# Moving square sums, a softmax guard and one MLP tile in a step-planned transformer kernel

## The chip, the cores and the metric

The kernel runs on one Trainium2 chip, on 8 cores. Each core computes one of the eight sequences of the batch, with no exchange between the cores. The metric is the device time of the slowest core in microseconds.

## The reference

The input is x of shape (8, 2048, 1024). The first block is attention with 16 heads of 64, with rotary positions, then a residual and a layer norm. The second block has two layers. Each has attention in windows of 512 tokens (8 heads, unit-length queries and keys, xpos rotation) and a gated MLP of hidden size 2730, with half of the channels shifted by one token before each part. A residual and a layer norm close it.

```
q = _split_heads(x @ wq_w + wq_b); k = ...; v = ...
q, k = _rope(q, k)
attn = softmax(einsum('bhqd,bhkd->bhqk', q, k) * scale)
x = _layernorm(x + (attn @ v) @ wo_w + wo_b)
for l in range(DEPTH): x = _layer(x, ...)      # windowed attention, then
    # h = layernorm(shift_token(x)) @ w1 + b1; a, g = split(h); x = x + (a * gelu(g)) @ w2 + b2
```

## The kernel before

Every engine's program is written out from one plan (class `Plan`). The plan is a list of steps, and each engine walks the same list and issues its own part of each step. A step of the first block's attention is one unit: one key tile of 128 tokens against a chunk of 512 queries, for one pair of heads. On TensorE it holds, in this order, two score matmuls (L1056, L1057) into banks 0 to 3, some "job" matmuls, and the two value matmuls (L1119) of the unit two steps earlier, which gather in banks 4 and 5. ScalarE takes one exponential per unit (L1522). There are 8 pairs of heads, 4 chunks per pair and 16 steps per chunk (kt = 0 to 15). At a chunk's seam the values of the third step wait for VectorE to copy banks 4 and 5 out (L1289), so step kt = 2 has no value matmuls and kt = 3 has twice as many.

Jobs are pieces of other work that fill TensorE. They use banks 6 and 7. While pair p is attended, the queries and keys of pair p + 1 are projected: jobs K and Q, 8 matmuls of 512 columns each (L1162), four of each kind. Each is evicted by three VectorE operations (L1453, L1454, L1456) and added and squared on GpSimd (L892, L897). Job s (one matmul, L1169) sums the squares, and a maximum over it is taken on VectorE (L1459). From the eight maxima of a pair comes a guard, the bias of the exponential, so that it can't overflow. Its entry G1 in the plan holds the products and maxima on VectorE (L1317 to L1324) and the square root by two ScalarE activations (L1571, L1573). Entry G2 is the bias on VectorE (L1327). The first exponential of a pair waits for its guard. Job V (8 matmuls, L1154) projects values; twelve such tiles are left for the first three pairs.

In the last pair the jobs are W (output projection, 8 matmuls, L1175, evicted at L1463 and L1465) and X (transposes of the normed rows, L1190, evicted at L1471 and L1473). In the two layers they are k, q, v (L1203, L1199), o (4 matmuls, L1209, evicted at L1481 with a statistic at L1484) and h (8 transposes, evicted by ScalarE at L1622).

`push` puts jobs into a queue. `step` takes matmuls from it, `mm` at a time, and `bank` names the bank. In the narrow phases it alternates between 6 and 7. A job's first matmul waits until the job before it in the same bank has been evicted. The list `left` holds, by the plan, from which step a bank is free; only K, Q, s and V jobs look at it. In `pairs` the jobs of a pair are spread evenly over a given number of steps (60 of 64; 42 of 48 where three chunks of pair 6 run).

At the end of each layer the MLP begins while the last four row tiles (12 to 15) are still to be normed. Nine MLP tiles (`first`) are set between their output projection, their layer norm (statistics L1389, L1393, then L1407, L1411) and their transposes h. A tile is 16 matmuls (L1242), a gelu on ScalarE (L1595) and a product on VectorE (L1350).

Queues that matter beside these: SyncE carries the row tiles in and out, and in the layers it writes each row tile out and reads half of it back one row shifted; GpSimd's queue carries the weights.

## Time and profile before

| what | us |
|---|---|
| median of 3 runs | 2444.74 |
| lowest and highest of them | 2296.75, 2567.76 |
| profiled execution | 2300.41 |
| its span on the slowest core (core 2) | 2298.9 |
| spans of the eight cores | 2281.3 to 2298.9 |
| busy: PE (matmul), DVE, ACT, POOL | 2064.6, 1134.9, 1124.9, 679.1 |

Times count from the first instruction. PE is TensorE, DVE is VectorE, ACT is ScalarE, POOL is GpSimd, SP is SyncE. The attention of the first block runs from about 90 us to 760 us, the first layer from there to about 1500 us with its MLP, and the second layer after it. A duration of a matmul includes its way through the array, so two that follow each other overlap, and the time from start to start says what one costs. The granted clock is TensorE's, as a share of 2.4 GHz.

### The profile page before, as it was taken

The page shows a single profiled execution, that of the slowest core. Times are in us where ns is not written, and L with a number is a line of the kernel's source. Part 1 is how long each engine was busy: PE and PEld are TensorE (multiplying, and loading weights), DVE is VectorE, ACT ScalarE, POOL GpSimd, SP SyncE. Part 2 cuts the span into 40 slices and gives each one's busy share as a digit, 9 for nine tenths or more (in the row PEclk, how much of TensorE's full clock was granted, in tenths as well). Part 3 has the DMA queues.
Part 4 walks back from the last instruction along what each step waited for, and adds up shares of the span by engine and source line. Part 5 has one row for each costly group of instructions (what it writes and reads, how often), then busy time and mean ns, then how long its engine had stood idle before and what let it go on. Part 6 is the DMA issues. An engine that isn't in the chain of part 4 may idle for free.

```text
span 2298.9 us, 33402 instructions; the slowest of 8 cores (2281.3 to 2298.9 us)
## 1 busy us (share of the span) xinstructions
PE 2064.6 (90%) x10119; PEld 849.7 (37%) x10320; DVE 1134.9 (49%) x1759; ACT 1124.9 (49%) x1340; POOL 679.1 (30%) x558
## 2 busy tenths in 40 slices
PE   5999999989889778888899999997788889999998
PEld 2323222222223333333444444443333344444443
DVE  5565566555747756776322221115677742222354
ACT  2488889888777247675312211215667532212100
POOL 3243244433434564420110002226442011000453
PEclk9999999999999889999999999999998999999999
DMA  8200010300103240234562214423024356221343
GB/s 226 38 10 1 10 29 19 65 10 1 50 25 111 95 153 28 87 109 145 117 112 37 37 19 109 139 86 117 28 84 111 133 127 116 37 37 19 126 159 128
DMA packets 51929, 177.68 MB, mean 77 GB/s; under 512 B 6704, under 2 KB 7088, under 8 KB 49584
## 3 DMA queue, kind: packets, MB, share of 16 engines
q1 hardware_dynamic: 36640, 124.15, 15.4%
q0 software_dynamic: 15120, 51.39, 13.1%
q8 instruction: 93, 1.52, 0.3%
q14 instruction: 76, 0.62, 0.1%
HBM read 184.95 MB, written 41.95 MB: 99 GB/s over the span
## 4 chain that ended last, share of the span: by engine, by line
PE 71%; DVE 10%; issue 7%; ACT 5%; DMA 3%; POOL 2%; SPq 1%; DVEq 0%; ACTq 0%; POOLq 0%
PE PS L1242 24%; PE PS L1257 13%; PE PS L1119 8%; PE PS L1056 6%; PE PS L1162 5%; PE PS L1154 2%; PE PS L1175 2%; PE PS L1203 2%; PE PS L1199 2%; PE PS L1209 1%; PE PS L1131 1%; DMA spill_x<-ARENA 1%; ACT ARENA L1522 1%; DMA ARENA<-x 1%; DVE ARENA L1431 1%
## 5 line engine op out<-in xcount | busy, mean ns | idle before, releaser
L1522 ACT ACTIVATE ARENA<-PS,gbias 128x1024 bf16<-128x1024 f32 x512 | 552.1, 1114 | 98.8 <-PE PS L1057 97.5
L1242 PE MATMUL PS<-ARENA 128*128 128x512 bf16 x2634 | 586.4, 382 | 6.1 <-DVE ARENA L1350 3.1
L1242 PEld LDWEIGHTS PS<-ARENA 128*128 128x128 bf16 x2688 | 264.6, 99 | 324.0 <-issue 13.7
L1595 ACT ACTIVATE ARENA<-PS,b_s 128x512 f32<-128x512 f32 x168 | 115.2, 687 | 465.0 <-PE PS L1242 464.9
L1350 DVE SCALAR_TENSOR_TENSOR ARENA<-PS,b_s,ARENA 128x512 bf16<-128x512 f32 x168 | 126.1, 750 | 429.6 <-ACT ARENA L1595 429.4
L1119 PE MATMUL PS<-ARENA 128*128 128x512 bf16 x1002 | 302.9, 387 | 13.1 <-ACT ARENA L1522 8.1
L1257 PE MATMUL PS<-ARENA 128*128 128x512 bf16 x1379 | 306.1, 382 | 5.9 <-DVE ARENA L1344 4.4
L1056 PE MATMUL PS<-ARENA 64*128 64x512 bf16 x512 | 200.5, 392 | 13.7 <-ACT ARENA L1522 11.3
L1057 PE MATMUL PS<-ARENA 64*128 64x512 bf16 x512 | 201.2, 393 | 0.0
L1257 PEld LDWEIGHTS PS<-ARENA 128*128 128x128 bf16 x1408 | 137.8, 98 | 170.2 <-issue 9.7
L950 POOL DMA_DIRECT2D ARENA<-l_w x36 | 19.0, 528 | 579.2 <-PE PS L1242 578.3
L1533 ACT ACTIVATE ARENA<-PS,lbias 128x1024 bf16<-128x1024 f32 x144 | 154.6, 1084 | 55.7 <-PE PS L1074 55.5
L892 POOL TENSOR_TENSOR ARENA<-ARENA 128x512 bf16<-128x512 f32 x64 | 83.2, 1300 | 319.5 <-DVE ARENA L1456 319.5
L1162 PE MATMUL PS<-ARENA 128*128 128x512 bf16 x490 | 152.9, 391 | 5.8 <-DVE ARENA L1439 2.2
L1289 DVE COPY ARENA<-PS 128x1024 f32<-128x1024 f32 x64 | 78.2, 1221 | 151.1 <-PE PS L1119 114.4
L1203 PE MATMUL PS<-ARENA 128*128 128x512 bf16 x496 | 131.2, 396 | 22.5 <-DVE ARENA L1431 14.7
L909 POOL TENSOR_TENSOR ARENA<-ARENA 128x512 f32<-128x512 f32 x64 | 87.4, 1365 | 212.3 <-DVE ARENA L1431 210.8
L1356 DVE TENSOR_TENSOR ARENA<-PS,ARENA 128x1024 f32<-128x1024 f32 x32 | 39.2, 1225 | 206.8 <-PE PS L1257 189.4
L1056 PEld LDWEIGHTS PS<-ARENA 64*128 64x128 bf16 x512 | 47.5, 93 | 233.8 <-issue 233.7
L1119 PEld LDWEIGHTS PS<-ARENA 128*128 128x128 bf16 x1024 | 90.9, 98 | 115.8 <-issue 42.5
L1311 DVE RECIPROCAL ARENA<-ARENA 128x128 f32<-128x128 f32 x128 | 111.9, 918 | 2.2
L1577 ACT ACTIVATE rstd<-mv,eps_s 128x1 f32<-128x1 f32 x64 | 18.6, 291 | 188.5 <-DVE mv L1393 188.4
(125 smaller groups left out, 2579.7 us busy)
## 6 DMA issues: line engine op xcount, KB each, us to landing
ARENA<-spill_x SPq DMA_DIRECT2D x80, 512.0 KB, 4.1
spill_x<-ARENA SPq DMA_DIRECT2D x64, 512.0 KB, 2.6
ARENA<-l_w POOLq DMA_DIRECT2D x44, 512.0 KB, 5.2
ARENA<-x SPq DMA_DIRECT2D x32, 512.0 KB, 6.7
ARENA<-l_w POOLq DMA_DIRECT2D x44, 256.0 KB, 8.1
ARENA<-xpos SPq DMA_DIRECT2D x8, 1024.0 KB, 7.4
ARENA<-spill_x SPq DMA_DIRECT2D x32, 256.0 KB, 2.8
out<-ARENA SPq DMA_DIRECT2D x16, 512.0 KB, 2.8
```

The source lines that it names most:

```text
L1056: e.matmul(S[:, 0:512], kt[0:64, i * 128:(i + 1) * 128], q[0:64, :], start=True, stop=True)
L1057: e.matmul(S[:, 512:1024], kt[64:128, i * 128:(i + 1) * 128], q[64:128, :], start=True, stop=True).then_inc(s.T_qk, 1)
L1119: k = e.matmul(bank(4 + h), m.V[a][i][:, 64 * h:64 * h + 128], P[:, h * 512:(h + 1) * 512], start=first, stop=final)
L1162: k = e.matmul(out, m.WQK[a % 2][:, c * 256 + col:c * 256 + col + 128], m.XW[b][:, c, :], start=c == 0, stop=c == 7)
L1203: k = e.matmul(out, m.LQK[:, col:col + 128], m.XW[a][:, c, :], start=c == 0, stop=c == 7)
L1242: k = e.matmul(bank(2 * p + ag), m.W1[cc % 4][:, c * 256 + ag * 128:c * 256 + ag * 128 + 128], m.XW[b][:, c, :], start=c == 0, stop=c == 7)
L1257: k = e.matmul(bank(2 * (t % 3) + h), m.H2[t // 4][cc][:, (t % 4) * 128:(t % 4 + 1) * 128], m.W2[:, cc * D + h * 512:cc * D + (h + 1) * 51 ...
L1311: e.reciprocal(r, r).then_inc(s.V_rc, 1)
L1350: e.scalar_tensor_tensor(m.H2[b][cc], bank(2 * mlp_pair(i)[0]), b1c[:, cc:cc + 1], m.GL[i % 3], ALU.add, ALU.mult).then_inc(s.V_h2, 1)
L1522: e.activation(exps(u), bank(2 * (u % 2), 2), AF.Exp, bias=gbias[a % 2][:, b:b + 1], scale=GSCALE).then_inc(s.S_exp, 1)
L1533: e.activation(exps(u).rearrange("p (h t) -> p h t", h=2)[:, :, 0:width], bank(2 * (u % 2), 2).rearrange("p (h t) -> p h t", h=2)[:, :, 0: ...
L1595: e.activation(m.GL[i % 3], bank(2 * mlp_pair(i)[0] + 1), AF.Gelu, bias=b1c[:, NHC + cc:NHC + cc + 1]).then_inc(s.S_gel, 1)
```

## The change

The order of jobs and the place of some entries change; no operation is added or taken away.

1. Each square sum s is queued right behind its own K or Q job, and is taken at the earliest six steps after that job ended (`squared`). While a K or Q job is open in one bank, a ready s may go into the other bank in the middle of it. The jobs are renumbered afterwards by when they end (`renumber`).
2. The bank is now the one that is free earlier by `left`, with 6 on a tie, and `left` is set when a job ends rather than at the end of the step.
3. The guard's ScalarE part becomes an entry of its own, GA, at step +4 after the last s (before: with G1 at +1). G2 goes to +6 (before: +3).
4. A pair's jobs are spread over 60 steps in pairs 0 to 2, 48 steps in pairs 3 to 5, and 36 steps in pair 6 (before: 60, 60, 42). Step kt = 2 of each chunk takes two job matmuls more, up to five. V tiles go behind the third and the eighth projection instead of in front.
5. The MLP tile (3, 0) moves from the later list into the group around the last transposes, and one tile more runs before the layer norm of row tiles 12 to 15.

```diff
-PAIR_JOBS = [("K", 0), ("K", 1), ("K", 2), ("s", 4), ("K", 3), ("s", 5), ("Q", 0), ("s", 6), ("Q", 1), ("s", 7),
-             ("Q", 2), ("s", 0), ("Q", 3), ("s", 1), ("s", 2), ("s", 3)]
     def bank(self, job):
-        return 13 - max(6, self.banks[-1]) if self.banks else 6
+        return 6 if self.left.get(6, -2) <= self.left.get(7, -2) else 7
     def step(...):
+        if self.open is not None and qk is not None and not self.wide:
+            other = 13 - self.banks[self.open[0]]
+            i = next((i for i, (_, job) in enumerate(self.queue) if job[0] == "s" and self.squared(job)), None)
+            if i is not None and self.left.get(other, -2) + 1 <= now:
+                s.segs.append((len(self.jobs), 0, 1))
+                s.done.append(len(self.jobs))
+                self.jobs.append(self.queue.pop(i)[1])
+                self.banks.append(other)
+                self.left[other] = now + 1
+                mm -= 1
...
-                i = next((i for i, (ready, _) in enumerate(self.queue) if ready <= now), None)
+                i = next((i for i, (ready, job) in enumerate(self.queue) if ready <= now and self.squared(job)), None)
...
+                self.left[self.banks[g]] = now + (2 if self.jobs[g][0] in "KQ" else 1)
...
-            self.left[self.banks[g]] = now + (2 if self.jobs[g][0] in "KQ" else 1)
+    def squared(self, job):
+        kind, l, a, b = job
+        if kind != "s" or a == 0:
+            return True
+        return self.ended.get(("K", 0, a, b - 4) if b >= 4 else ("Q", 0, a, b), self.now()) + 6 <= self.now()
     def follow(...):
             self.later[now + 1].append(("G1", 0, a))
-            self.later[now + 3].append(("G2", 0, a))
+            self.later[now + (4 if a else 1)].append(("GA", 0, a))
+            self.later[now + (6 if a else 3)].append(("G2", 0, a))
     def attention(self):
+        tiles = iter(range(4, NT))
+        for p in range(NP - 1):
+            for c in range(8):
+                kind, c4 = ("K", c) if c < 4 else ("Q", c - 4)
+                self.push(kind, 0, p + 1, c4)
+                self.push("s", 0, p + 1, c4 + (4 if kind == "K" else 0))
+                if p < 3 and c in (2, 7):
+                    for _ in range(2):
+                        self.push("V", 0, next(tiles), 1)
+            if p < NP - 2:
+                self.pairs([(p, j) for j in range(4)], 48 if p > 2 else 60)
+        self.pairs([(6, 0), (6, 1), (6, 2)], 36)
     def pairs(...):
-            want = min(total, -(-total * (s + 1) // steps))
-            self.step(min(most, want - given), qk=u)
+            want = min(total, -(-total * (s + 1) // steps) + (2 if kt == 2 else 0))
+            self.step(min(5 if kt == 2 else 3, want - given), qk=u)
     def layer(...):
-        for cc, b in first[2:4]:
+        for cc, b in first[2:5]:
...
-        for k, (cc, b) in enumerate(first[4:]):
+        for k, (cc, b) in enumerate(first[5:] + [(3, 0)]):
...
-        rest = [(cc, 3) for cc in range(3)] + [(cc, b) for cc in range(3, NHC) for b in range(4)]
+        rest = [(cc, 3) for cc in range(3)] + [(3, b) for b in range(1, 4)] + [(cc, b) for cc in range(4, NHC) for b in range(4)]
     # ScalarE
-                    if what == "G1":
+                    if what == "GA":
```

## Rows read from the trace of the kernel before

**Rows 1.** The page's first line.

```profile
span 2298.9 us, 33402 instructions; the slowest of 8 cores (2281.3 to 2298.9 us)
```

**Rows 2.** Windows of L1057 alone: stretch, length, PE and weight loads busy, clock, DMA.

```profile
89.70:334.39 244.69, 74.24 (x192) 17.78 (x192) 1.00 0.03 5
334.39:571.66 237.27, 75.89 (x192) 17.85 (x192) 0.96 0.17 30
571.66:642.44 70.78, 19.66 (x48) 4.49 (x48) 0.93 0.15 53
642.44:660.16 17.72, 6.63 (x16) 1.51 (x16) 0.91 0.00 1
```

**Rows 3.** Timeline: start, length, engine, line; four steps of PE, ACT's exponentials.

```profile
159.80 0.39 PE L1056 MATMUL PS<-ARENA 64*128 64x512 bf16 x1
...
161.09 0.39 PE L1056 MATMUL PS<-ARENA 64*128 64x512 bf16 x1
...
162.17 0.39 PE L1056 MATMUL PS<-ARENA 64*128 64x512 bf16 x1
...
163.03 0.39 PE L1056 MATMUL PS<-ARENA 64*128 64x512 bf16 x1
...
649.88 13.16 ACT L1522 ACTIVATE ARENA<-PS,gbias 128x1024 bf16<-128x1024 f32 x13
```

**Rows 4.** Timeline at the end of pair 0, then one row of the waits.

```profile
160.12 0.61 PE L1162 MATMUL PS<-ARENA 128*128 128x512 bf16 x2
...
164.71 1.04 POOL L897 TENSOR_TENSOR ARENA<-ARENA 128x512 bf16<-128x512 bf16 x1
...
165.90 0.38 PE L1169 MATMUL PS<-ARENA,ones_s 128*128 128x512 bf16 x1 [2.16 <-POOL ARENA L897]
...
167.13 1.11 ACT L1522 ACTIVATE ARENA<-PS,gbias 128x1024 bf16<-128x1024 f32 x1 [2.35 <-PE PS L1057]
...
169.02 1.11 ACT L1522 ACTIVATE ARENA<-PS,gbias 128x1024 bf16<-128x1024 f32 x1
...
PE PS L1169 <- POOL ARENA L897: 18.6, 7, 3.0
```

**Rows 5.** A window of all engines (PEclk third from the end), PE's timeline in it.

```profile
642.00:645.50 3.50, 3.17 (x11) 0.51 (x10) 0.00 (x0) 2.71 (x3) 0.13 (x1) 0.50 0.00 0
...
642.45 0.60 PE L1056 MATMUL PS<-ARENA 64*128 64x512 bf16 x1
...
643.95 0.60 PE L1056 MATMUL PS<-ARENA 64*128 64x512 bf16 x1
```

**Rows 6.** Timeline during the guard of the last pair.

```profile
632.88 9.24 POOL L868 TENSOR_TENSOR ARENA<-ARENA 128x1024 f32<-128x1024 f32 x4 [0.27 <-POOL ARENA L940]
632.94 2.31 DVE L1322 COPY gsw<-gprod 64x4 f32<-64x4 f32 x1
...
637.64 0.30 ACT L1571 ACTIVATE gc<-gc,tiny_s 128x4 f32<-128x4 f32 x1 [4.49 <-DVE gc L1324]
```

**Rows 7.** Timeline around row tiles 12 to 15, first and second layer.

```profile
1100.01 0.69 DVE L1389 BATCH_NORM_STATS2 stats<-ARENA 128x6 f32<-128x512 f32 x1 [2.91 <-DMA ARENA<-spill_x]
...
1104.01 1.01 PE L1190 MATMUL PS<-ident_s,ARENA 128*128 128x128 bf16 x8 [4.67 <-DVE ARENA L1411]
...
1849.25 0.69 DVE L1389 BATCH_NORM_STATS2 stats<-ARENA 128x6 f32<-128x512 f32 x1 [2.26 <-DMA ARENA<-spill_x]
...
1853.24 0.61 PE L1190 MATMUL PS<-ident_s,ARENA 128*128 128x128 bf16 x8 [4.02 <-DVE ARENA L1411]
```

**Rows 8.** Timeline behind a transpose X in the last pair.

```profile
703.25 0.81 PE L1175 MATMUL PS<-ARENA 128*128 128x512 bf16 x3
...
703.93 0.42 DVE L1473 COPY ARENA<-PS 128x512 bf16<-128x512 bf16 x1
```

**Rows 9.** Timeline at a transpose h behind a job o, first layer.

```profile
996.02 0.61 PE L1190 MATMUL PS<-ident_s,ARENA 128*128 128x128 bf16 x8 [1.60 <-DVE ARENA L1481]
...
996.48 0.68 DVE L1481 TENSOR_TENSOR ARENA<-PS,ARENA 128x512 f32<-128x512 f32 x1
```

More of the change, by code:

```diff
@@ L193, in __init__, with renumber @@
         self.layer(1)
+        self.renumber()
         self.index = {j: g for g, j in enumerate(self.jobs)}
+    def renumber(self):
+        order = [g for st in self.steps for g in st.done]
+        at = {g: k for k, g in enumerate(order)}
+        self.jobs = [self.jobs[g] for g in order]
+        self.banks = [self.banks[g] for g in order]
+        for st in self.steps:
+            st.segs = [(at[g], m0, m1) for g, m0, m1 in st.segs]
+            st.done = [at[g] for g in st.done]
     def bank(self, job):
@@ L269, in follow @@
             self.later[now + 1].append(("G1", 0, a))
-            self.later[now + 3].append(("G2", 0, a))
+            self.later[now + (4 if a else 1)].append(("GA", 0, a))
+            self.later[now + (6 if a else 3)].append(("G2", 0, a))
+            self.ended[("G2", a)] = now + (6 if a else 3)
         elif kind == "W" and b == 1:
@@ L322, in attention @@
     def attention(self):
-        for p in range(NP - 2):
-            if p < 4:
-                for t in range(4 * p + 4, min(4 * p + 8, NT)):
-                    self.push("V", 0, t, 1)
-            for kind, c in PAIR_JOBS:
-                self.push(kind, 0, p + 1, c)
-            self.pairs([(p, j) for j in range(4)], 60, 3)
-        for kind, c in PAIR_JOBS:
-            self.push(kind, 0, NP - 1, c)
-        self.pairs([(6, 0), (6, 1), (6, 2)], 42, 3)
+        tiles = iter(range(4, NT))
[10 more added lines that the diff above has]
+        self.pairs([(6, 0), (6, 1), (6, 2)], 36)
         for p, j in ((7, 0), (7, 1), (7, 2), (6, 3), (7, 3)):
@@ L342, in attention, with pairs @@
             self.step(8)
-    def pairs(self, chunks, steps, most):
+    def pairs(self, chunks, steps):
         total = self.mm_left()
@@ L353, in pairs @@
             self.units.append((n, kt, kt == 0, kt == NT - 1))
-            want = min(total, -(-total * (s + 1) // steps))
-            self.step(min(most, want - given), qk=u)
+            want = min(total, -(-total * (s + 1) // steps) + (2 if kt == 2 else 0))
+            self.step(min(5 if kt == 2 else 3, want - given), qk=u)
             given = total - self.mm_left()
-        assert self.mm_left() == 0, (chunks, self.mm_left())
+        assert self.ended[("G2", p + 1)] < self.now() and self.mm_left() == 0
     def window_jobs(self, l, w):
```

## The prediction

> **What bounds the kernel now.** I read the page first. The profiled execution spans 2298.9 us [rows 1] and took 2300.4 us as a whole, so 1.5 us lie around the span. TensorE (PE) is busy 90% of it, but a busy share doesn't say what a stage waits for, so the next view is the windows of the score matmul L1057. One such matmul is one step of the attention: 192 steps (three pairs of heads) take 244.69 us, the next 192 take 237.27, the next 48 take 70.78, and the first 16 of the last pair 17.72 [rows 2]. The granted clock is 1.00 only in the first of these stretches.
>
> The third view is PE's timeline, for the price of one step. From one L1056 to the next, a step with two job matmuls takes 1.29 us (159.80 to 161.09), the next with one takes 1.08, and the next with none 0.86 [rows 3]. So a step costs PE 0.86 us plus 0.215 per job matmul. On ScalarE (ACT) thirteen exponentials back to back took 13.16 us, which is 1.00 us from start to start (the last one's 1.11 taken off, over twelve) [rows 3]. A step with one job or more is therefore set by PE, a step with none by ACT.
>
> The fourth view is the end of a pair. The last projection's matmuls end at 160.73, its square leaves GpSimd (POOL) at 165.75, and the square sum L1169, which stands next in PE's queue, starts at 165.90 after an idle 2.16 us [rows 4]. Behind it in PE's queue stand the value matmuls of that step and all later scores, so ACT runs dry. Such a wait comes once in each of seven pairs, 18.6 us in all [rows 4]. The exponentials after it start at 167.13 and 169.02: 1.89 us where 1.00 is normal, because the guard's two activations sit between them [rows 4]. After the last of these waits PE runs at half its clock (0.50, 1.2 GHz) with 1.51 us for a step without jobs [rows 5].
>
> **The change: squares and guard.** No arithmetic is removed and no DMA added. Per pair PE does the same 72 job matmuls (104 where value projections are included), and DVE, ACT and POOL the same instructions. What changes is when. A square sum goes in six steps after its projection. Square ready after projection end is 5.0 us [rows 4]; six steps with 1.5 jobs on average last 7.1 us, six without jobs 6.0. So the wait at L1169 should go, and PE has score, value and job matmuls in front of it as cover. If that cover were short, a wait of up to 2.2 us would come back at each late square. The guard's ln moves to four steps after the last sum, its bias to six.
>
> Pairs 0 to 2: 192 steps x 0.86 plus 312 jobs x 0.215, less 0.86 for the first two steps that have no values yet, is 231.4 us. The last four steps of each pair have no jobs and are set by ACT: 12 x 0.14 = 1.7. Sum 233.1 against 244.7 measured [rows 2]: 11.6 saved.
>
> Pairs 3 to 5 get their jobs in 48 of the 64 steps instead of 60. 144 steps x 0.86 plus 216 x 0.215 is 170.3. The other 48 steps go at ACT's 1.00: 48.2. This costs something: 48 steps without jobs waste 0.14 each, where only 12 did. In this stretch ACT is the bound, so the guard's 0.9 us (1.89 less 1.00 [rows 4]) is no longer hidden: 2.7 for three pairs; a chunk seam without jobs I put at 0.3 each, 0.9. Sum 222.1 against 237.3: 15.2 saved.
>
> Pair 6 over its three chunks: jobs in 36 steps, 36 x 0.86 plus 72 x 0.215 = 46.4, twelve steps at 1.00, the guard 0.9, the seam 0.3: 58.6. Here there is one more wait that the change doesn't remove. POOL adds the output bias to four row tiles (L868, 9.24 us in one row), and under it the guard's tiny copy on DVE takes 2.31 us and ACT waits 4.49 us for the guard [rows 6]. By my count of the steps these adds (behind POOL's product in step 41 of the 48) again meet the guard's DVE part (step 42), and ln now waits three steps, 3 us of cover. About 3 us stay, and 2 more for half-clock steps behind them. Sum 63.6 against 70.8: 7.2 saved. The 16 steps that follow start at full clock: 16.3 against 17.7, 1.4 saved. Bounds of the collision: 0 if the guard comes first, 5 as now. The Trainium skill, "SBUF — State Buffer", section "Who interferes with whom", says that a DVE copy in a 2-port mode, or an operation with two SBUF inputs, and a GpSimd instruction that reads SBUF block each other for a whole instruction. The stretched copy agrees with it; by the rule alone each guard operation could lose one 2.3 us add, four of them 9.2 us, by the sum above 5.
>
> **More jobs in the third step.** Step kt=2 has no values, and kt=3 has two sets. With one job in kt=2 PE now runs ahead and idles 0.3 to 0.5 us at kt=3. My sums above already count PE without this idle time, so it has no gain of its own.
>
> Attention together: 11.6 + 15.2 + 7.2 + 1.4 = 35.4 us saved.
>
> **The MLP tile.** One tile of 16 matmuls (3.4 us) moves ahead of the transposes of row tile 12, twice. PE waits there 4.67 and 4.02 us for the layer norm [rows 7]. The tile's own DVE product also comes ahead of the statistics in DVE's queue, which delays them by 3.4. Of that the wait for the shifted rows' DMA before the fourth statistic covers 2.91 us in the first layer and 2.26 in the second [rows 7]. What is left, 0.5 and 1.2, delays the layer norm. So 2.9 and 2.3 are saved, together 5.2; bounds 0 and 6.9. The W2 loads on POOL's queue now wait for the last transposes from tile 9 on; only weight loads for later stand behind them.
>
> **The bank rule, which reaches further than the squares.** The old rule alternates between banks 6 and 7. The new one takes the bank left earlier and on a tie takes 6. When two jobs end in one step both banks have the same mark, and if 6 was the later, the next job goes into the bank just filled and has to wait for its eviction. I applied the rule to the order of jobs behind the square sums. In the output projection this falls seven times on a W job behind a transpose X. There W starts at 703.25, while the X copy ends at 704.35 [rows 8]: with about 0.1 for the semaphore 1.1 lost, on steps that PE sets (three jobs each): 7 x 1.1 = 7.5, bounds 0 and 8.4. In the two layers it falls nine times on a near neighbour. In the worst of them h starts at 996.02 and o's eviction ends at 997.16 [rows 9]. Bounds 0 and 1.2 each; I take 0.55, since several of these waits are followed by others that can absorb them: 5.
>
> **Sum.** -35.4 - 5.2 + 7.5 + 5 = -28.1 us. On 2300.4 that is 2272. The three runs shown have a median of 2444.74, 6% above the profiled execution, and a lowest of 2296.75, within 0.2% of it; I forecast on the profiled execution's level, ratio 0.988.
>
> **Rivals.** (a) The forecast, 0.62.
>
> (b) The bank repeats cost nothing and the guard escapes POOL's adds: 2272 - 12.5 - 5 = 2254. For it: W and h queue next to waits of other kinds that might move. Against: in the W stretch PE sets each step. 0.14.
>
> (c) The waits move rather than go. A projection whose eviction meets the bank copy and reciprocals on DVE delivers its square late, or the jobs packed into 48 steps meet DVE. If half of the attention's gain goes, 2272 + 17.7 = 2290. Against: 5.0 us of need against 6.0 of cover [rows 3, 4]. 0.14.
>
> (d) Slower than before: the jobless steps cost PE its clock. Then a step takes 1.51 us instead of 1.00 [rows 5], and with 48 + 12 = 60 of them this is 30.6: 2303, above the 2300 of before. It decides from 55 of the 60 steps on (28.1 / 0.51). Against: the steps from 649.88 on ran at 1.00 without jobs [rows 3], and the low clock here followed a PE wait each time. 0.07. The Trainium skill, "TensorE: Matmul & The Clock Gate", section "What's actually happening", says that the slow clock is the default and activity releases it; it speaks for (d) as far as jobless steps count as less activity.
>
> (e) A large part isn't the waits at all and the kernel stays within 5 us of 2300: 0.03.
>
> **Range and chances.** All rewards and no bank cost gives 2254; half the attention's gain gives 2290. 2254 to 2290 leaves out (d), (e) and the tail under (b). A measurement of this kernel tells about 2% from no change, 46 us. Faster by more needs under 2254: 0.12, most of it from (b). Slower by more needs over 2346: (d) with repeats at their upper bound and waits at the squares on top; 0.04. Within 2%: 0.84.
>
> **What would show it.** Right: no L1169 wait on L897; windows of 64 steps near 78 us for pairs 1 and 2 and 74 for pairs 3 to 5; clock 1.00 from 90 to 571 us; PE waits of about 1.1 us at L1175 for L1473; the transpose wait down from 4.7 to about 1.8 us. Wrong: L1169 waits again, 1.51 us steps in the jobless quarter of a pair, or W and o jobs without new waits. What would spoil it most is a gap in my count of steps, since I worked the new order out by hand.

## The result, and the profile after

| | before | after |
|---|---|---|
| median, us | 2295.8 | 2291.2 |
| executions in it | 17 | 19 |
| profiled execution, us | 2300.4 | 2292.4 |
| its span on the slowest core (core 2 both times), us | 2298.9 | 2290.9 |

The ratio is 0.9975, with a 95% interval of 0.9964 to 0.9985. By the ratio the change makes the kernel faster by about 5.7 us (the medians differ by 4.6), less than the 2% that would count as more than the same. The forecast was 2272.0, with a range of 2254 to 2290, so the time lies above the range. Some executions of every kernel but that of experiment 2 ran at a lower clock on the cores of one die; medians and ratios leave them out.

Lines after L1026 have moved down by 29: L1057 is now L1086, L1162 is L1191, L1154 is L1183, L1175 is L1204, L1119 is L1148, L1289 is L1318, L1459 is L1488 and L1389 is L1418. In the experiments built on the new kernel they lie another 3 or more lower; each row is explained beside it.

The page after, its first line, PE's busy time and the granted clock in 40 slices:

```profile
span 2290.9 us, 33402 instructions; the slowest of 8 cores (2269.3 to 2290.9 us)
...
PE 2048.1 (89%) x10119; PEld 848.3 (37%) x10320; DVE 1151.0 (50%) x1759; ACT 1125.1 (49%) x1340; POOL 678.1 (30%) x558
...
PEclk9999999999999899889999999999999999999999
```

The windows of the second score matmul L1086 alone (stretch, length, PE, weight loads, clock, DMA), which answer to [rows 2], and behind them PE's waits from 84 to 640 us (engine, tile, line, what it waited for: sum, times, longest):

```profile
84.70:333.26 248.56, 74.28 (x192) 17.80 (x192) 1.00 0.05 9
333.26:560.82 227.56, 74.28 (x192) 17.80 (x192) 1.00 0.18 30
560.82:623.42 62.60, 18.58 (x48) 4.45 (x48) 1.00 0.18 60
623.42:639.87 16.45, 6.19 (x16) 1.48 (x16) 1.00 0.00 1
```

```profile
PE PS L1191 <- DVE mx L1488: 6.1, 6, 2.0
...
PE PS L1183 <- DVE mx L1488: 4.7, 3, 1.6
...
PE PS L1148 <- DVE ARENA L1318: 3.0, 3, 1.0
```

Three of the four stretches are shorter and on this core all four are at full clock, where the second, third and fourth were not [rows 2]. The 18.6 us of waiting of the square sum for POOL [rows 4] have gone from the list. But pairs 0 to 2 take 248.6 us instead of 244.7. There a new kind of wait has come: PE waits for the maximum over a square sum on DVE (L1488), three times ahead of a value projection (L1183, 4.7 us) and twice ahead of a Q projection (L1191, 3.1 us). Of the other four waits in the row of L1191, three lie in pairs 3 to 5 (0.9 us together) and one of 2.0 us in pair 6.

Where it happens is at a chunk's seam. The timeline of PE and DVE (start, length, engine, line) in the third chunk of pair 1:

```profile
209.47 1.23 DVE L1318 COPY ARENA<-PS 128x1024 f32<-128x1024 f32 x1 [4.20 <-PE PS L1148]
...
210.61 0.74 DVE L1482 SCALAR_TENSOR_TENSOR ARENA<-PS,bqk_s,ARENA 128x512 f32<-128x512 f32 x1
...
212.78 0.68 DVE L1488 TENSOR_REDUCE mx<-PS 128x1 f32<-128x512 f32 x1
...
213.49 1.06 DVE L1335 COPY ARENA<-ARENA 64x512 f32<-64x512 f32 x1
213.91 0.81 PE L1191 MATMUL PS<-ARENA 128*128 128x512 bf16 x3 [1.62 <-DVE mx L1488]
```

Q1 was put into the bank of the square sum s7. That sum's matmul came directly behind the scores of 209.23, but its reduction (L1488) stands in DVE's queue behind the copy of the two value banks (L1318) and the three operations of Q0's eviction, so it ends at 213.46 and PE idles 1.62 us. On three of the eight cores (0, 5 and 7) the clock fell behind this same wait, and pair 1 took them 84.9 us instead of 83.4. Here is the window of all engines behind it on core 0, and then on core 2 (PEclk third from the end):

```profile
214.50:216.50 2.00, 2.00 (x6) 0.46 (x5) 1.87 (x3) 0.00 (x0) 1.17 (x2) 0.50 0.00 0
214.50:216.50 2.00, 2.00 (x11) 0.60 (x8) 1.86 (x3) 0.93 (x1) 0.95 (x1) 1.00 0.00 0
```

The same kind of wait happens some 20 us later, at the seam of the fourth chunk, where a value projection goes into the bank of s2:

```profile
231.69 1.23 DVE L1318 COPY ARENA<-PS 128x1024 f32<-128x1024 f32 x1 [4.35 <-PE PS L1148]
...
232.83 0.68 DVE L1488 TENSOR_REDUCE mx<-PS 128x1 f32<-128x512 f32 x1
...
233.87 0.38 PE L1183 MATMUL PS<-ARENA 128*128 128x512 bf16 x1 [1.57 <-DVE mx L1488]
```

In the W stretch behind the attention, PE's waits from 661 to 749 us (two rows) and three of them in the timeline:

```profile
PE PS L1204 <- DVE ARENA L1502: 6.3, 4, 2.4
PE PS L1085 <- ACT ARENA L1551: 5.0, 2, 3.4
```

```profile
695.48 0.81 PE L1204 MATMUL PS<-ARENA 128*128 128x512 bf16 x3 [2.40 <-DVE ARENA L1502]
706.57 0.81 PE L1204 MATMUL PS<-ARENA 128*128 128x512 bf16 x3 [1.39 <-DVE ARENA L1506]
...
717.16 0.81 PE L1204 MATMUL PS<-ARENA 128*128 128x512 bf16 x3 [1.48 <-DVE ARENA L1502]
```

L1502 and L1506 are the X copies, so this is the repeated bank that the forecast described, at 1.4 to 2.4 us each. On this core there is one wait more, of 3.4 us for an exponential, while ACT itself waits for a statistic in DVE's late queue; behind it PE ran at 0.50. The stretch (48 steps) took 75.9 us before and 87.4 now on this core; the median over the eight cores went from 75.9 to 83.7.

In what follows, the length of a stretch is the median over the eight cores of one profiled execution. Where two kernels have the same attention (before and 8, after and 3), these medians agree within 0.3 us for pairs 0 to 6. The W stretch repeats less well: 83.7 us in the kernel after and 86.9 in experiment 3. The stretches of the layers move by several us from one execution to the next, so for them the median over executions counts.

### The profile page after: what moved, and what is told of

Its sections match the earlier page's. It is cut to its first block, busy times and chain, and to the rows that moved or that the text cites. A ratio compares the mean times of both kernels' runs of the same rounds, so it can differ in the third digit from the quotient of the medians.

```text
span 2290.9 us, 33402 instructions; the slowest of 8 cores (2269.3 to 2290.9 us)
## 1 busy us (share of the span) xinstructions
PE 2048.1 (89%) x10119; PEld 848.3 (37%) x10320; DVE 1151.0 (50%) x1759; ACT 1125.1 (49%) x1340; POOL 678.1 (30%) x558
## 3 DMA queue, kind: packets, MB, share of 16 engines
q1 hardware_dynamic: 36640, 124.15, 15.5%
q8 instruction: 93, 1.52, 0.3%
## 4 chain that ended last, share of the span: by engine, by line
PE 71%; DVE 10%; issue 8%; ACT 5%; DMA 3%; SPq 1%; POOL 1%; DVEq 0%; ACTq 0%; POOLq 0%
PE PS L1271 24%; PE PS L1286 13%; PE PS L1148 8%; PE PS L1085 6%; PE PS L1191 5%; PE PS L1232 2%; ACT ARENA L1551 2%; PE PS L1183 2%; PE PS L1204 2%; PE PS L1228 2%; PE PS L1160 1%; PE PS L1238 1%; DMA spill_x<-ARENA 1%; DVE ARENA L1460 1%; DVE ARENA L1459 1%
## 5 line engine op out<-in xcount | busy, mean ns | idle before, releaser
L1148 PE MATMUL PS<-ARENA 128*128 128x512 bf16 x996 | 295.6, 381 | 13.5 <-ACT ARENA L1551 5.0
L1085 PE MATMUL PS<-ARENA 64*128 64x512 bf16 x512 | 197.1, 385 | 19.9 <-ACT ARENA L1551 13.7
L1086 PE MATMUL PS<-ARENA 64*128 64x512 bf16 x512 | 198.3, 387 | 0.0
L1191 PE MATMUL PS<-ARENA 128*128 128x512 bf16 x495 | 150.4, 387 | 11.3 <-DVE mx L1488 6.1
L938 POOL TENSOR_TENSOR ARENA<-ARENA 128x512 f32<-128x512 f32 x64 | 87.3, 1364 | 217.8 <-DVE ARENA L1460 214.9
L1318 DVE COPY ARENA<-PS 128x1024 f32<-128x1024 f32 x64 | 78.2, 1222 | 137.4 <-PE PS L1148 101.2
L1085 PEld LDWEIGHTS PS<-ARENA 64*128 64x128 bf16 x512 | 47.4, 93 | 235.9 <-issue 235.8
L1148 PEld LDWEIGHTS PS<-ARENA 128*128 128x128 bf16 x1024 | 89.5, 98 | 118.0 <-issue 42.6
L1340 DVE RECIPROCAL ARENA<-ARENA 128x128 f32<-128x128 f32 x128 | 111.9, 919 | 2.9
L1606 ACT ACTIVATE rstd<-mv,eps_s 128x1 f32<-128x1 f32 x64 | 18.6, 291 | 189.5 <-DVE mv L1422 189.5
```

Of the source, the lines that this page charges most:

```text
L1085: e.matmul(S[:, 0:512], kt[0:64, i * 128:(i + 1) * 128], q[0:64, :], start=True, stop=True)
L1086: e.matmul(S[:, 512:1024], kt[64:128, i * 128:(i + 1) * 128], q[64:128, :], start=True, stop=True).then_inc(s.T_qk, 1)
L1148: k = e.matmul(bank(4 + h), m.V[a][i][:, 64 * h:64 * h + 128], P[:, h * 512:(h + 1) * 512], start=first, stop=final)
L1191: k = e.matmul(out, m.WQK[a % 2][:, c * 256 + col:c * 256 + col + 128], m.XW[b][:, c, :], start=c == 0, stop=c == 7)
L1340: e.reciprocal(r, r).then_inc(s.V_rc, 1)
```

## The experiments

Theory: the gains forecast in the attention are real but are given back at the seams, where DVE's queue delays the reduction of a square sum, and by the bank rule, which reuses the bank just filled. Rivals: the square's lateness has only moved to other places (the guard, the jobless steps), or the bank rule is cheap and the square sums alone are at fault. The table has the results in one place, with the number of executions in a median in brackets. "Beside it" is the median of the kernel before in the same series, on the same chip, and the ratio is taken against that series. Experiments 9 and 10 ran on another chip than the others, and the series differ by up to 2.7 us, so differences of that size between experiments of different series say little by themselves.

| experiment | median us | beside it | ratio, interval | pairs 0-2 | pairs 3-5 | pair 6 |
|---|---|---|---|---|---|---|
| before | 2295.8 (17) | | | 245.5 | 235.5 | 70.8 |
| after | 2291.2 (19) | 2295.8 | 0.9975 (0.9964 to 0.9985) | 248.6 | 227.6 | 62.6 |
| 1, other bank on a tie | 2270.8 (4) | 2296.3 | 0.9882 (0.9854 to 0.9911) | 248.3 | 227.6 | 61.1 |
| 2, before with the new bank rule | 2325.8 (4) | 2296.3 | 1.0125 (1.0095 to 1.0155) | 254.3 | 235.5 | 75.2 |
| 3, after without the tile | 2301.9 (11) | 2296.3 | 1.0026 (1.0009 to 1.0043) | 248.6 | 227.6 | 62.7 |
| 4, (1) with banks held at seams | 2312.3 (6) | 2296.3 | 1.0068 (1.0045 to 1.0091) | 255.7 | 227.6 | 61.1 |
| 5, (1) with sums later | 2263.4 (3) | 2294.6 | 0.9872 (0.9850 to 0.9893) | 243.9 | 226.6 | 60.8 |
| 6, (1) without third-step jobs | 2275.0 (5) | 2294.6 | 0.9912 (0.9898 to 0.9926) | 250.1 | 228.9 | 61.0 |
| 7, (1) over 52 steps | 2275.9 (5) | 2294.6 | 0.9914 (0.9901 to 0.9926) | 248.3 | 234.0 | 62.1 |
| 8, before with the tile | 2285.3 (5) | 2294.6 | 0.9954 (0.9941 to 0.9966) | 245.4 | 235.8 | 70.8 |
| 9, (5) with the reduction first | 2261.5 (5) | 2297.3 | 0.9826 (0.9789 to 0.9863) | 239.9 | 226.6 | 60.2 |
| 10, (1) with the old guard | 2286.6 (9) | 2297.3 | 0.9942 (0.9920 to 0.9963) | 250.9 | 236.9 | 65.1 |

**1. The other bank on a tie.** The kernel after, with the old rule where both banks have the same mark.

```diff
-        return 6 if self.left.get(6, -2) <= self.left.get(7, -2) else 7
+        a, b = self.left.get(6, -2), self.left.get(7, -2)
+        if a == b and self.banks:
+            return 13 - max(6, self.banks[-1])
+        return 6 if a <= b else 7
```

> The changed kernel with one edit: when banks 6 and 7 have the same mark, the job goes into the bank that was not used last (changed kernel: bank 6). Theory A, the tie rule gave the gain back: the seven W jobs behind X no longer wait 1.5 us each for the X copy (10 us), the projection behind s7 in the third chunk of pairs 0 to 2 no longer waits 1.6 to 2 us (6 us), the layers get 2 us back. About 18 us faster than the changed kernel, 24 us faster than before, near 2272 us. Theory B, the lost gain lies in the packing of jobs and VectorE's load around the seams, and the bank is incidental: the waits move to other jobs, within 4 us of the changed kernel, near 2290 us.

This one comparison is worth 20.3 us (2291.2 to 2270.8). It lands on the 2272 that was forecast for the whole change, which is a coincidence: that sum holds 12.5 us for repeated banks, which this version doesn't pay. 7.8 us of the gain are in the W stretch, which is back at 75.9 us, and 1.5 in pair 6. Here are the windows of the score matmul of pairs 0 to 2 and 3 to 5, two of PE's waits in pairs 0 to 2, and the only DVE wait left in the W stretch (L1194, L1186 and L1207 are K/Q, V and W; L1486 is the shuffle of an eviction, L1491 the maximum, L1495 W's addition):

```profile
88.19:336.51 248.32, 74.22 (x192) 17.75 (x192) 1.00 0.05 9
336.51:564.09 227.58, 74.22 (x192) 17.75 (x192) 1.00 0.17 30
```

```profile
PE PS L1186 <- DVE mx L1491: 4.7, 3, 1.6
PE PS L1194 <- DVE ARENA L1486: 3.9, 3, 1.3
...
PE PS L1207 <- DVE ARENA L1495: 0.9, 1, 0.9
```

Pairs 0 to 2 have hardly gained: the wait of Q1 for the maximum is gone, one of 1.3 us for an eviction has come in its place, and the 1.57 us ahead of the value projection are as before. So the tie isn't what holds pairs 0 to 2. DVE's timeline shows what the eviction stands behind at the third chunk's seam in pair 2 (two sum copies L1338 and L1339, reciprocals L1343), and PE's wait for it follows at 306.68:

```profile
300.18 1.06 DVE L1338 COPY ARENA<-ARENA 64x512 f32<-64x512 f32 x1
301.27 1.15 DVE L1339 COPY ARENA<-ARENA 64x512 f32<-64x512 f32 x1
302.52 2.58 DVE L1343 RECIPROCAL ARENA<-ARENA 128x128 f32<-128x128 f32 x3
...
305.59 0.73 DVE L1486 STREAM_SHUFFLE ARENA<-PS 128x512 f32<-128x512 f32 x1
```

**2. The bank rule alone, on the kernel before.** The new rule in `bank`, and `left` set when a job ends.

```diff
-        return 13 - max(6, self.banks[-1]) if self.banks else 6
+        return 6 if self.left.get(6, -2) <= self.left.get(7, -2) else 7
```

> The kernel before with the new bank rule alone (free earlier by the plan, 6 on a tie, mark set when the job ends). Theory A: the W stretch is 8 to 11 us longer and the layers 2 to 3 us, so 10 to 14 us slower than before, near 2308 us; the attention of pairs 0 to 6 unchanged or up to 5 us worse where ties fall between a projection and a square sum. Theory B: within 3 us of before.

29.5 us slower than the kernel before, 8.8 of them in pairs 0 to 2, 4.4 in pair 6 and 10.9 in the W stretch (75.9 to 86.8). The rule costs something in the attention too, where the forecast priced it at nothing. This is the whole new rule, where experiment 1 took back the tie alone, so the two costs aren't of quite the same edit.

**3. Without the MLP tile.** The kernel after, the tile (3, 0) back in the later list.

```diff
-        for cc, b in first[2:5]:
+        for cc, b in first[2:4]:
-        for k, (cc, b) in enumerate(first[5:] + [(3, 0)]):
+        for k, (cc, b) in enumerate(first[4:]):
```

> The changed kernel with the MLP tile (3, 0) left where it was. The tile alone is worth 2.9 us in the first layer and 2.3 us in the second by the forecast: 5 us slower than the changed kernel, with the waits of 4.7 and 4.0 us at the transposes of row tile 12 back. If the tile's own VectorE product delays the layer norm by its whole 3.4 us, the two are the same.

10.7 us slower than the kernel after; the forecast had 5.2 for the tile. The fourth statistic's wait for the rows' DMA has grown (timeline of DVE on core 7, first layer; L1418 is the statistic):

```profile
1106.00 0.69 DVE L1418 BATCH_NORM_STATS2 stats<-ARENA 128x6 f32<-128x512 f32 x1 [4.37 <-DMA ARENA<-spill_x]
```

**4. Banks held at the seams.** Experiment 1, and a bank whose job ends in step kt = 1 counts as free two steps later, so that no projection is opened in a bank that DVE hasn't emptied.

```diff
-                self.left[self.banks[g]] = now + (2 if self.jobs[g][0] in "KQ" else 1)
+                self.left[self.banks[g]] = now + (2 if self.jobs[g][0] in "KQ" else 1) + self.seam(qk)
```

> As e1, and a bank whose job ends in step kt = 1 of a chunk counts as free two steps later, since VectorE's copy of banks 4 and 5 stands ahead of its eviction. Theory A1: the wait of about 1.6 us before the double value step of the fourth chunk in pairs 0 to 2 (a V job in the bank of s2) goes, three times: 4 to 5 us faster than e1. Theory B1: the jobs held back crowd the steps behind and ScalarE runs dry there instead: same as e1 within 2 us.

It didn't settle the question. Pairs 1 and 2 became about 2.5 us longer each, with 5.1 us of PE waits for a value projection's eviction in three places and 4.6 us for the maximum still there. Holding a bank only sent the jobs into other waits. Part of the loss is the clock: on core 5, where it stayed at full speed, pair 1 took 84.2 us, against 83.2 in experiment 1, and on cores 1 and 2, where it fell behind two of these waits, 87.3. The condition also held in the layers' chunks, where it changed the banks and cost about 20 us per layer, so its total says nothing on the attention.

**5. The copies of the sums and the reciprocals later.** Experiment 1, with DVE's two sum copies and four reciprocals three steps later in pairs 0 to 5, and POOL's products as much later.

```diff
-                        sums.setdefault(now + (0 if last else 1), []).append(n)
+                        sums.setdefault(now + (0 if last else 1 + late), []).append(n)
-                            recips.setdefault(now + (0 if last else 2 + k), []).append((n, k))
+                            recips.setdefault(now + (0 if last else 2 + late + k), []).append((n, k))
```

> The kernel of the first experiment (bank not used last on a tie) and, for the chunks of pairs 0 to 5, DVE's two sum copies and four reciprocals three steps later than now (and POOL's products three steps later as well), so that they stand behind the evictions and the reduction of the chunk's seam instead of ahead of them. Theory 'DVE's queue at the seam': in pairs 0 to 2 PE still waits twice per pair, 1.3 us for a projection's eviction and 1.6 us for a square sum's reduction, because both stand behind the bank copy, the copies of the sums and the reciprocals. With 2.2 us of copies and 2.6 of reciprocals out of the way these two waits should shrink below 0.5 us each, a pair from 83.2 to about 81, and the whole by 6 to 8 us from the first experiment: ratio about 0.985. Rival 'PE waits for something else there, or the copies are in the way three steps later just as much': pairs 0 to 2 stay at 83.2 and the ratio at 0.988. Pairs 3 to 5 should stay at 75.8 by both.

The wait for the eviction (3.9 us in three) is gone, the one for the maximum stays. Pairs 0 to 2 become 4.4 us shorter and pairs 3 to 5 another 1.0. PE's only wait for DVE in pairs 0 to 2:

```profile
PE PS L1186 <- DVE mx L1492: 4.7, 3, 1.6
```

No instruction was taken away, and the same six DVE operations cost less elsewhere: half of the theory is shown. The other half missed: the wait for the maximum didn't shrink, since in front of that reduction only the bank copy stands.

**6. Without the jobs in the third step.** Experiment 1, at most three job matmuls in every step.

```diff
-            want = min(total, -(-total * (s + 1) // steps) + (2 if kt == 2 else 0))
-            self.step(min(5 if kt == 2 else 3, want - given), qk=u)
+            want = min(total, -(-total * (s + 1) // steps))
+            self.step(min(3, want - given), qk=u)
```

> The kernel of the first experiment without the two extra job matmuls in each chunk's third step (at most three in every step again). By the forecast's step they have no gain of their own, since PE is counted without idle time: same as the first experiment, 0.988. The other theory: with two jobs less in the third step PE runs ahead, waits 0.3 to 0.5 us for the fourth score bank or exponential in each of the 27 chunks, and the jobs come back as work in steps that PE sets: up to 10 us slower than the first experiment, ratio 0.992.

4.1 us slower than experiment 1: 1.8 in pairs 0 to 2 and 1.3 in pairs 3 to 5 by the stretches. The jobs in the third step are worth something, somewhat under half of the other theory's upper bound. In the plan they take place in the first two of a pair's four chunks only; in pairs 0 to 2 no bank is free at kt = 2 of the other two.

**7. Jobs of pairs 3 to 5 over 52 steps instead of 48.**

```diff
-                self.pairs([(p, j) for j in range(4)], 48 if p > 2 else 60)
+                self.pairs([(p, j) for j in range(4)], 52 if p > 2 else 60)
```

> The kernel of the first experiment with the jobs of pairs 3 to 5 spread over 52 of the 64 steps instead of 48. By the sum in the forecast each jobless step wastes 0.14 us of PE; twelve fewer of them make the three pairs 1.7 us shorter (75.8 to 75.2 each): ratio 0.9875. If the guard (last sum, then six steps) now ends so near the next pair's first exponential that ACT waits for it, each pair is longer instead, by up to 1 us, and the ratio 0.989 or more.

Fewer jobless steps, yet 6.4 us more in pairs 3 to 5. The timeline of DVE and ACT in the last chunk of pair 3 (L1343 are the reciprocals, L1491 the maximum over the last square sum, L1603 the guard's ln):

```profile
402.79 3.39 DVE L1343 RECIPROCAL ARENA<-ARENA 128x128 f32<-128x128 f32 x4
406.09 0.63 DVE L1491 TENSOR_REDUCE mx<-PS 128x1 f32<-128x512 f32 x1
...
409.59 0.30 ACT L1603 ACTIVATE gc<-gc,tiny_s 128x4 f32<-128x4 f32 x1 [1.68 <-DVE gc L1356]
```

In experiment 1 the same two lines of DVE read

```profile
400.35 0.95 DVE L1343 RECIPROCAL ARENA<-ARENA 128x128 f32<-128x128 f32 x1
401.22 0.63 DVE L1491 TENSOR_REDUCE mx<-PS 128x1 f32<-128x512 f32 x1
```

By the plan the last square sum comes in step kt = 7 of the chunk instead of kt = 4. With 48 steps its reduction stands ahead of three of the four reciprocals, with 52 behind all four, and ACT, the bound of this stretch, waits 4.5 us in three pairs for the guard. So the 48 steps are worth more than PE's sum says, for one thing because they bring the last square sum ahead of most of DVE's queue at the seam. The 4.5 us aren't the whole of it: PE also waits in these pairs 2.0 us for a square on POOL and 3.1 us for an eviction, three times each, where in experiment 1 it waits 0.9 us for the maximum and 3.2 for the bank copy. How the 6.4 us divide wasn't tested.

**8. The MLP tile alone, on the kernel before.** The same edit as in experiment 3, the other way round.

> The kernel before with the MLP tiles reordered as in the change, and nothing else of it. By the forecast's term this is 5.2 us faster (2.9 and 2.3, what is left of the tile behind the statistics' DMA wait): ratio 0.9977. By what the experiment without the tile showed (about 11 us, more than the tile itself hides) the waits of the transposes and the PE time at half clock behind them go too, and it is 9 to 12 us faster: ratio 0.995 to 0.996.

9.3 us faster than the kernel before by the medians, 10.6 by the ratio (interval 7.8 to 13.5). That agrees with the 10.7 of experiment 3: the tile's own gain is 9 to 11 us in either kernel.

**9. The reduction first.** Experiment 5, and where a square sum ends in the step in which DVE copies a finished chunk's value banks, its reduction is issued ahead of the copy.

```diff
+                early = st.done[:1] if ends and st.done and JOBS[st.done[0]][0] == "s" else []
+                for g in early:
+                    vector_job(e, g, own)
                 for u in (u for u in st.av if UNITS[u][3]):
                     ...
                     e.tensor_copy(m.RAB[n % 2], bank(4, 2)).then_inc(s.V_oe, 1)
```

> The kernel of the fifth experiment (sum copies and reciprocals three steps later) and, where a square sum ends in the step in which DVE copies the two value banks of a finished chunk (1.22 us), its reduction ahead of that copy. Theory 'DVE's queue at the seam': the one wait of PE left in pairs 0 to 2 there is the 1.57 us ahead of a value projection whose bank waits for a square sum's reduction, and that stands behind the bank copy. With 1.22 us of copy out of the way it falls to about 0.4 us; the next chunk's first values then may wait up to 0.7 us for the copy. So 0.5 to 1.2 us per pair in pairs 0 to 2, 2 to 3 us in all: pairs 0 to 2 at 80.8 instead of 81.7, ratio 0.984 to 0.986. Rival 'the copy is what everything there waits for': the wait only goes over to the value matmuls, pairs 0 to 2 at 81.7, same time as the fifth.

Pairs 0 to 2 fall from 243.9 to 239.9 us, more than expected, and PE waits for DVE nowhere in them. These are PE's two largest waits there (both for ACT's exponential, L1559), and the windows of the score matmul:

```profile
PE PS L1151 <- ACT ARENA L1559: 2.9, 7, 0.7
PE PS L1088 <- ACT ARENA L1559: 2.3, 4, 0.7
```

```profile
85.62:325.57 239.95, 74.21 (x192) 17.76 (x192) 1.00 0.05 8
325.57:552.14 226.57, 74.21 (x192) 17.75 (x192) 1.00 0.17 31
```

So DVE's queue at the seam accounts for 8.4 us of pairs 0 to 2 (experiments 5 and 9 together), more than the 3.1 us by which the change had made them longer. This is also the fastest version: 2261.5 us, ratio 0.9826, with no operation less than in the kernel before.

**10. The old times of the guard.** Experiment 1, ln at +1 and the bias at +3.

```diff
-            self.later[now + (4 if a else 1)].append(("GA", 0, a))
-            self.later[now + (6 if a else 3)].append(("G2", 0, a))
+            self.later[now + 1].append(("GA", 0, a))
+            self.later[now + 3].append(("G2", 0, a))
```

> The kernel of the first experiment with the guard as it was before: ScalarE's ln and exp one step after the last square sum instead of four, the bias three steps after it instead of six. The guard's chain on DVE takes from 3 us (the reduction of the last sum to the last maximum) upward, and one step is 1.0 to 1.3 us, so ScalarE should stand 1.5 to 3 us ahead of ln in each of the seven pairs. In pairs 0 to 2 PE is ahead of it by at most half a step and loses most of that; in pairs 3 to 5 ScalarE is the bound and loses all. So 10 to 20 us slower than the first experiment: ratio 0.993 to 0.997. The other theory, that the spreading is worth nothing because ScalarE catches up in steps that PE sets: same as the first experiment, 0.988.

15.7 us slower than experiment 1: 2.6 in pairs 0 to 2, 9.3 in pairs 3 to 5 and 3.9 in pair 6. ACT waits for the guard's chain (timeline of ACT, end of pair 0):

```profile
160.83 0.30 ACT L1603 ACTIVATE gc<-gc,tiny_s 128x4 f32<-128x4 f32 x1 [1.40 <-DVE gc L1356]
```

Pairs 0 to 2, where PE sets the steps, lose less than ACT waits for the guard (4.2 us in three pairs); pairs 3 to 5, where ACT is the bound, lose more than three times as much.

## Why the forecast was wrong

The sum was made on core 2, and the profile after is of core 2 too. So the stretches can be set side by side, in us:

| stretch | before | forecast | measured | miss |
|---|---|---|---|---|
| pairs 0 to 2 | 244.7 | 233.1 | 248.6 | +15.5 |
| pairs 3 to 5 | 237.3 | 222.1 | 227.6 | +5.5 |
| pair 6 | 70.8 | 63.6 | 62.6 | -1.0 |
| first 16 steps of pair 7 | 17.7 | 16.3 | 16.4 | +0.1 |
| W stretch | 75.9 | 83.4 | 87.4 | +4.0 |

These come to 24.1. To them comes the rest of the span, the layers above all, 1.1 us longer than forecast, and against them stands a start of the attention that was 5.0 us earlier (89.70 to 84.70). That makes 20.2, and the profiled execution missed the forecast by 2292.4 - 2272.0 = 20.4, the difference being rounding.

**Squares and guard, pairs 0 to 2: the step that failed.** The first half was right: L1169's wait on L897 is gone. But a window of 64 steps was to be near 78 us in pairs 1 and 2, and it is 83.4 and 83.3. The step "so the wait at L1169 should go" checked the square's path only and took PE as continuous in all other steps. The new order also puts a reduction between a square sum and the next projection of the same bank, in the middle of a pair, and DVE's queue at a seam holds 1.2 us of bank copy, 2.2 of evictions, 2.2 of sum copies and four reciprocals. This is rival (c), where a wait moves to DVE; I had priced it as half of the attention's gain, and its evidence against (5.0 us of need, 6.0 of cover) concerned the path through POOL, not the bank behind the sum. Experiment 1 moved one of the two waits, experiment 5 removed the moved one (4.4 us), experiment 9 the other (3.9 us). Even without them pairs 0 to 2 take 239.9 against 233.1. Of the remaining 6.8 us, I read from the plan that a pair has ten steps without a job there rather than four, which at 0.14 us would be 18 x 0.14 = 2.5, an estimate; the rest wasn't tested. Those steps are no fault of the change, as the plan before has eleven a pair.

**Pairs 3 to 5: right in kind, 5.5 us short.** Sixteen jobless steps a pair were summed; the plan has 24, mostly one in six, right behind the step in which a projection and a square sum end together and both banks wait for their eviction. At 0.14 us each that would be 3 x 8 x 0.14 = 3.4 us, an estimate. The comparison with "only 12" such steps before was wrong too: the plan before has ten in each of these pairs, 30 in all. The other 2.1 us weren't tested; PE waits 1.0 us for DVE's bank copy once a pair, at the first seam, where 0.3 was taken. The clock stayed at 1.00 on all eight cores, which refutes rival (d): no step of 1.51 us stands in the jobless quarter. Experiments 10 and 7 show what the stretch owes to each part: the guard's later times are worth 9.3 us here, and the 48 steps 6.4 against 52.

**Pair 6: near the forecast by errors that cancel.** The forecast's own terms (46.4, 12.0, 0.9 and 0.3) add up to 59.6 and not 58.6, so with the 5 us for the collision they give 64.6, against 62.6 measured. The collision was mostly avoided: the guard's ln waited 0.76 us where it was 4.49 [rows 6], against 3 forecast, and no half-clock steps follow on this core. On the other side stands a wait of 2.0 us for the maximum over a square sum (the longest in the row of L1191), which the sum didn't have. In the timeline the bias then meets one of the adds:

```profile
620.53 0.30 ACT L1600 ACTIVATE gc<-gc,tiny_s 128x4 f32<-128x4 f32 x1 [0.76 <-DVE gc L1353]
620.68 2.35 POOL L897 TENSOR_TENSOR ARENA<-ARENA 128x1024 f32<-128x1024 f32 x1 [0.27 <-POOL ARENA L969]
...
621.23 1.82 DVE L1356 TENSOR_SCALAR gbias<-gc 128x4 f32<-128x4 f32 x1 [0.79 <-ACT gc L1602]
```

**Third step: its gain was counted, not absent.** "No gain of its own" is right only in that the sum had left idle time out everywhere; taken away, it costs 4.1 us.

**The MLP tile: mechanism right, the clock left out.** Forecast 5.2 with an upper bound of 6.9, shown 9.3 and 10.7. The transposes' own wait on core 2 hardly fell (DVE's statistic and PE's transpose after, and the window behind them):

```profile
1096.72 0.69 DVE L1418 BATCH_NORM_STATS2 stats<-ARENA 128x6 f32<-128x512 f32 x1 [2.52 <-DMA ARENA<-spill_x]
...
1100.71 1.01 PE L1219 MATMUL PS<-ident_s,ARENA 128*128 128x128 bf16 x8 [4.28 <-DVE ARENA L1440]
```

```profile
1100.00:1105.00 5.00, 4.29 (x17) 2.08 (x18) 4.39 (x6) 2.07 (x3) 0.00 (x0) 0.50 0.23 95
```

But in the first layer core 2 is the worst of the eight. The median time from the first to the fourth statistic fell from 5.8 to 3.2 us there and from 6.2 to 2.9 in the second layer, where 2.9 is what it takes without any wait. So on about half the cores the DMA wait ended altogether. The first statistic did come 3.4 us later, as forecast: 12.2 us behind the first MLP tile after the output projection, where it was 8.8, on every core and in both layers. The fourth came 0.8 and 0.2 us later by the medians, where 0.5 and 1.2 were forecast. So this part is worth 3.4 less these, 2.6 and 3.3 us, together 5.9, and its term of 5.2 was about right.

What the forecast left out is the clock. PE runs at half of it behind a wait of over 4 us, in the row above 0.50 for 5 us. In experiment 1, whose profiled core waits 2.1 us, the same place reads

```profile
1080.00:1085.00 5.00, 2.87 (x19) 1.34 (x18) 4.09 (x6) 4.05 (x11) 0.00 (x0) 1.00 0.92 351
```

From the fourth statistic to the end of the last transpose it takes 16.3 us where the clock stays up and up to 19.1 where it falls. The medians fell from 18.8 to 17.2 us in the first layer and from 18.1 to 16.3 in the second, 3.4 us together. With the 5.9 that makes 9.3 between these two profiled executions, the gain that experiment 8 shows. The forecast saw the half clock in the attention and didn't price it at the transposes.

**Bank rule: mechanism right, size short.** In the W stretch 7.5 us were forecast (7 x 1.1 is 7.7), with 8.4 as a bound; the median core shows 7.8 and core 2 11.5, with single waits up to 2.4 us where 1.1 was taken. The plan has the seven places of the forecast. In the layers it has fifteen where the hand count had nine; between the profiled executions of the kernel after and of experiment 1 the median core's layers differ by 5.8 us, where 5 were forecast. All of the tie rule together costs 20.3 us on the slowest core (experiment 1), where 12.5 were forecast, and 16.4 on the median core of these two executions. The bound of 1.2 us per place counted one eviction; what stood in front of it in DVE's queue wasn't in it.

The misses on the two sides, 8 us too little for the banks and 4 to 6 too little for the tile, largely cancel, which is luck. What made the forecast fail is pairs 0 to 2: 15.5 of the 20.4 us.

## What to carry to other kernels

When a wait is removed by moving an operation, follow the consumer too: the moved sum needed an eviction of its own, and what decides is what stands in front of that eviction in its engine's queue at that moment. A short reduction that frees a bank belongs ahead of a long copy and ahead of work that nobody waits for yet; here the order alone gave about 9 us (2270.8 to 2261.5), 8.4 of them in pairs 0 to 2. A rule that picks one of two buffers by a planned time needs a tie rule, and "not the one just used" is worth 20.3 us here.

## What the runs showed of the hardware

The copy of 64x512 f32 from SBUF to SBUF takes 0.42 us by itself and 1.06 to 1.38 beside an addition on GpSimd. In the timeline of experiment 5 the two copies stand one behind the other (L1339, L1340), and POOL's addition (L924) starts when the first is under way:

```profile
232.28 0.42 DVE L1339 COPY ARENA<-ARENA 64x512 f32<-64x512 f32 x1
232.40 1.44 POOL L924 TENSOR_TENSOR ARENA<-ARENA 128x512 bf16<-128x512 f32 x1 [5.50 <-DVE ARENA L1489]
232.74 1.38 DVE L1340 COPY ARENA<-ARENA 64x512 f32<-64x512 f32 x1
```

At the first seam shown above a sum copy takes 1.06 us (at 213.49), and in experiment 1 two of them, 1.06 and 1.15 us, lengthen the queue ahead of the eviction that PE waits for. The trace agrees here with the Trainium skill, "SBUF — State Buffer", section "Who interferes with whom", by which such a copy and a GpSimd instruction that reads SBUF block each other; by that rule the second copy stands until the addition has ended at 233.84 and then takes its 0.42, 1.52 us in all, and it took 1.38. The 64 reductions L1488 from PSUM took 0.63 to 0.69 us on core 2 of the kernel after.

TensorE's granted clock stayed at 1.00 through whole stretches of steps without jobs, at 1.00 us each, on all eight cores of the kernel after. It fell to 0.50 behind single waits of 3.4 and 4.3 us (at 729 and at 1100 us on core 2). Behind shorter waits the same kernel went both ways: behind the wait of 1.6 us at Q1 it fell on cores 0, 5 and 7 and stayed up on the other five, and behind a wait of 2.1 us at the transposes of the first layer it fell on core 4 of the kernel after and stayed up on core 4 of experiment 1. So the price of the clock belongs to waits here, not to steps without jobs, but the length of a wait alone doesn't tell whether it is paid.
